# Eight-core attention and gated MLP block: softmax weights of three token chunks transposed by DMA instead of by TensorE

## The edit

For chunks 1 to 3 of the kernel's own count (the second to the fourth) the eight TensorE transposes of a unit and the VectorE copy behind them are gone. SyncE issues one DMA transpose of the unit's 128x1024 bf16 weights from eb into at, once VectorE has divided them and TensorE has used the at buffer for the last time. ScalarE waits for that transfer before it writes the eb buffer again, and TensorE's AV waits for it. Chunk 0 keeps the old path. The layout of at changes so that both paths write it contiguously. The division of the unit before now stands right behind the maximum in VectorE's order in all chunks; before, in chunks 1 to 3, it came one beat later. Two residual loads and bias additions of a chunk are placed four beats later. TensorE gets matmuls whose product nobody reads: 6 and 4 around the first KV group, 7 and 5 around the last transpose of the first chunk's normalized tiles.

```diff
@@ class Attn, slot
-            if 0 <= k - 2 < NU:
+            if self.c == 0 and 0 <= k - 2 < NU:
                 put("AT", u - 2)
...
             if 0 <= k - 1 < NU:
-                self.due = u - 1
-
-        def settle(self):
-
-            if self.due is not None:
-                put("norm", self.due)
-                self.due = None
+                put("norm", u - 1)
+                if self.c > 0:
+                    put("ATD", u - 1)
@@ project
         if c > 0 and t < 2:
-            later(2, lambda: put("x0", c, t + 2))
-            later(7, lambda: put("bias", c, t + 2))
+            later(6, lambda: put("x0", c, t + 2))
+            later(11, lambda: put("bias", c, t + 2))
@@ chunk loop
             tick()
-            if beat % 3 == 1:
-                att.settle()
@@ tensor_program
+            def busy(n, out, rhs):
+
+                for _ in range(n):
+                    t.matmul(out, identB[:, :], rhs, start=True, stop=True)
+
@@ KV
+                        if c == 0 and k == 4:
+                            busy(6, bank(3), xbuf(0)[:, 0, :])
...
                     mm.then_inc(full[b], 1)
+                    if c == 0:
+                        busy(4, bank(3), xbuf(0)[:, 0, :])
@@ AV
-                    t.wait_ge(free[7], got(("AT", u + 1), 7))
+                    if u < NU:
+                        t.wait_ge(free[7], got(("AT", u + 1), 7))
+                    else:
+                        for uu in (u, u + 1):
+                            t.wait_ge(d_at[uu % NAT], at_loads(uu))
@@ x2T
+                    if (c, ti) == (0, NTC - 1):
+                        busy(7, bank(4), wp_sb[:, 0, 0:512])
                     t.wait_ge(s_out, out_n["LN1", c, ti])
...
+                    if (c, ti) == (0, NTC - 1):
+                        busy(5, bank(4), wp_sb[:, 0, 0:512])
@@ scalar_program, softmax
                     s.wait_ge(s_max, u + 1)
+                    if u - NE >= NU:
+                        s.wait_ge(d_at[(u - NE) % NAT], at_loads(u - NE))
@@ sync_program
+                elif kind == "ATD":
+                    u = step[1]
+                    y.wait_ge(s_norm, u + 1)
+                    old = (u - NAT) // 2 * 2
+                    y.wait_ge(full[4], got(("AV", old), 4))
+                    y.dma_start_transpose(
+                        at_sb[:, u % NAT, :, :, :, :].rearrange("p h a b w -> p (h a b) w"),
+                        e_sb[:, u % NE, :, :].rearrange("p x w -> p (x w)")
+                    ).then_inc(d_at[u % NAT], 16)
```

More of the change, by code:

```diff
@@ L102, in __init__ @@
         def __init__(self, c):
-            self.u0, self.k, self.due = NU * c, 0, None
+            self.c, self.u0, self.k = c, NU * c, 0
         def done(self):
@@ L326, in build_program @@
         e_sb = sb("eb", [128, NE, 4, WIN], BF16)
-        at_sb = sb("at", [128, NAT, 4, WIN], BF16)
+        at_sb = sb("at", [128, NAT, 2, 2, 2, 128], BF16)
         identB = sb("identB", [128, 128], BF16)
@@ L378, in build_program @@
         d_st = [sem(f"dst{r}") for r in range(NRB)]
+        d_at = [sem(f"dat{r}") for r in range(NAT)]
         d_last = [sem(f"dlast{n}") for n in range(2)]
@@ L383, in got, with at_loads @@
             return turn[use, b] + 1
+        def at_loads(u):
+            return 16 * sum(1 for v in range(NU, u + 1) if v % NAT == u % NAT)
         def x0_loads(c, t):
@@ L503, in tensor_program @@
                             for wt in range(2):
-                                off = h * 512 + cc * 256 + wt * 128
+                                off = h * 512 + wt * 256 + cc * 128
                                 mm = t.transpose(
@@ L521, in tensor_program @@
                                     bank(4)[h * 64:(h + 1) * 64, half * 256:(half + 1) * 256],
-                                    vt_sb[:, 2 * w + cc, :], at_sb[:, uu % NAT, 2 * h + cc, :],
+                                    vt_sb[:, 2 * w + cc, :], at_sb[:, uu % NAT, h, :, cc, :],
                                     start=cc == 0, stop=cc == 1, tile_position=(0, h * 64))
@@ L665, in vector_program @@
                     v.tensor_copy(
-                        at_sb[:, u % NAT, :, :],
-                        bankB(7)[:, 0:1024].rearrange("p (x w) -> p x w", x=4)
+                        at_sb[:, u % NAT, :, :, :, :].rearrange("p h a b w -> p (h a b w)"),
+                        bankB(7)[:, 0:1024]
                     ).then_inc(free[7], 1)
```

## The computation

```python
q = x @ q_w.T                      # 1024 -> 16 heads of 64
kv = x @ kv_w.T                    # one key and one value head, 64 each
attn = einsum('bhnwd,bnud->bhnwu', qb, kb) * SCALE   # windows of 256 tokens
attn = softmax(attn, axis=-1)
out = einsum('bhnwu,bnud->bhnwd', attn, vb)
x = _layernorm(x + out @ proj_w.T + proj_b)
gate, up = x @ wg.T, x @ wu.T      # 1024 -> 3072, int8 weights times 1/127
x = _layernorm(x + (silu(gate) * up) @ wd.T)
```

## The kernel as it stood

| | |
|---|---|
| median of 3 runs | 738.45 us |
| profiled execution, own time | 738.9 us |
| its span on the slowest core | 737.1 us |
| TensorE matmul busy | 710.0 us, 96% |
| VectorE / ScalarE / GpSimd busy | 400.7 / 249.9 / 102.7 us |
| share of TensorE in the chain that ended last | 88% |
| mean granted TensorE clock, the 8 cores | 0.991 to 0.996 |

### One profiled run, no edit

One profiled execution on the slowest core, in us unless ns is written; L12 is line 12 of the kernel. 1 busy time (PEld: TensorE's weight loads), 2 busy tenths in 40 slices (PEclk: granted clock), 3 DMA queues, 4 the chain that ended last, 5 costly groups with the idle time before them and its releaser, 6 DMA issues.

```text
span 737.1 us, 12030 instructions; the slowest of 8 cores (733.6 to 737.1 us)
## 1 busy us (share of the span) xinstructions
PE 710.0 (96%) x4072; PEld 337.6 (46%) x4072; DVE 400.7 (54%) x821; ACT 249.9 (34%) x731; POOL 102.7 (14%) x204
## 2 busy tenths in 40 slices
PE   5999988999999999999999999999999999999996
PEld 3444443444445444444444444444444444444442
DVE  0577854777686233777674334877673324433223
ACT  1465632454452112444442113445351202111012
POOL 6002001112011001112011011111110002111000
PEclk9999999999999999999999999999999999999999
DMA  8999802435444102636244014437144105444011
GB/s 129 172 188 291 293 30 115 144 115 152 135 130 147 39 29 95 220 116 188 70 143 144 28 58 177 139 119 193 52 146 122 59 28 189 154 143 144 1 58 57
DMA packets 23674, 91.21 MB, mean 124 GB/s; under 512 B 2624, under 2 KB 2624, under 8 KB 22592
## 3 DMA queue, kind: packets, MB, share of 16 engines
q0 software_dynamic: 18864, 73.67, 36.1%
q1 hardware_dynamic: 4608, 16.52, 5.9%
q10 hardware_dynamic: 144, 0.26, 0.1%
HBM read 62.39 MB, written 8.39 MB: 96 GB/s over the span
## 4 chain that ended last, share of the span: by engine, by line
PE 88%; DVE 6%; issue 3%; DMA 2%; ACT 1%; POOL 1%; DVEq 0%; ACTq 0%; POOLq 0%
PE ps L422 47%; PE ps L580 21%; PE ps L537 8%; PE ps L505 4%; PE ps L489 2%; PE ps L520 2%; DVE nm L646 2%; DMA hbuf<-wq 2%; PE ps L591 1%; DVE rb L608 1%; PE ps L547 1%; DVE eb L658 1%; PE ps L449 1%; ACT eb L776 1%; DVE at L665 1%
## 5 line engine op out<-in xcount | busy, mean ns | idle before, releaser
L422 PE MATMUL ps<-xb,wgu_sb 128*128 128x512 bf16 x1536 | 342.4, 380 | 1.2 <-DVE xb L680 1.2
L422 PEld LDWEIGHTS ps<-xb,wgu_sb 128*128 128x128 bf16 x1536 | 146.2, 98 | 181.8 <-issue 13.2
L776 ACT ACTIVATE eb<-ps,nm 128x256 bf16<-128x256 f32 x256 | 117.8, 472 | 140.9 <-DVE nm L646 140.9
L580 PE MATMUL ps<-wdres,hbuf 128*128 128x512 bf16 x720 | 159.0, 379 | 0.0
L689 DVE SCALAR_TENSOR_TENSOR tb<-tb,ps 128x512 f32<-128x512 f32 x96 | 65.7, 685 | 87.7 <-ACT tb L798 87.6
L580 PEld LDWEIGHTS ps<-wdres,hbuf 128*128 128x128 bf16 x720 | 69.7, 98 | 82.0 <-issue 0.6
L798 ACT ACTIVATE tb<-ps 128x512 f32<-128x512 f32 x96 | 57.1, 599 | 101.3 <-PE ps L422 100.8
L757 ACT ACTIVATE x2s<-rb,ln 128x1024 bf16<-128x1024 f32 x31 | 35.6, 1149 | 161.0 <-DVE ln L613 161.0
L865 POOL DMA_DIRECT2D wgu_sb<-wgu x96 | 53.7, 564 | 240.1 <-PE ps L422 236.4
L694 DVE SCALAR_TENSOR_TENSOR hbuf<-tb,ps 128x512 bf16<-128x512 f32 x96 | 66.0, 687 | 25.8 <-PE ps L422 20.6
L646 DVE TENSOR_REDUCE nm<-ps 128x4 f32<-128x1024 f32 x64 | 77.7, 1214 | 3.8 <-PE ps L489 3.8
(11 more groups left out here) (75 smaller groups left out, 336.8 us busy)
## 6 DMA issues: line engine op xcount, KB each, us to landing
wgu_sb<-wgu POOLq DMA_DIRECT2D x96, 512.0 KB, 3.6
rb<-xtm SPq DMA_DIRECT2D x16, 512.0 KB, 6.7
rb<-brep POOLq DMA_DIRECT2D x16, 512.0 KB, 6.1
y<-rb SPq DMA_DIRECT2D x15, 512.0 KB, 2.7
wdres<-wd POOLq DMA_DIRECT2D x3, 2048.0 KB, 16.3
hbuf<-wq POOLq DMA_DIRECT2D x8, 256.0 KB, 15.0
wpsb<-wp POOLq DMA_DIRECT2D x2, 1024.0 KB, 40.3
xb<-xfc POOLq DMA_DIRECT2D x2, 512.0 KB, 8.7
```

The lines of the kernel that those rows point to most:

```text
L422: last = t.matmul(out, lhs, rhs, start=i == 0, stop=i == len(pieces) - 1, tile_position=tpos)
L580: mm = t.matmul(bank(b + n)[:, 0:512], H_v[:, k, ti * 128:(ti + 1) * 128], wd_sb[:, k, n * 512:(n + 1) * 512], start=k == 0, stop=k == HC - 1)
L776: ex = s.activation(e_sb[:, u % NE, x, :], bank(b + h)[:, wt * 256:(wt + 1) * 256], AF.Exp, bias=nm_sb[:, u % 4, x:x + 1], accum_out=sums_ ...
```

## Measured

The edit cost 0.87% of the run time.

The changed kernel takes 745.37 us (median of 4 runs, 743.32 to 746.32) against 738.69 us before: ratio 1.0087, 95% interval 1.0075 to 1.0099, so it is slower by about 6.7 us. That is clear of the noise but under 2%, so with 2% as the mark for faster and slower it counts as the same. The ratios leave out disturbed executions, and where a median contains one, the other executions are given.

The account below looks back on a forecast made before the run. TensorE was taken to bound the kernel where the change acts. From 738.5 us: minus 29.2 for transposes, 1 for waits for divided weights, 2 for unread products, plus 3 for new waits, gives 709 us, range 701 to 729.

Parts of the forecast that it names:

- That TensorE bounds the MLP stretch, so that what leaves it shortens the end: Between 170 and 235 us TensorE is busy 63.95 of 65 us; time removed there shortens the end almost one for one.
- What the transposes cost on TensorE, put at 29.2 us: 48 of 64 units' transposes leave TensorE: 384 of 512 matmuls at 0.076 us each, a saving of 29.2 us.
- TensorE's waits for the divided weights, of which 1 us was counted: Most of these waits, 4.8 us in all, go where they lie in chunks 1 to 3; 1 us counted as saved.
- That a transpose has some 12 us and even twice 3.4 us hides, leaving 3 us of waits: From division to AV, about two slots hide each DMA transpose; queueing or slowed weight loads cost TensorE 3 us.
- The unread products, put at 2 us: At two lowered-clock stretches, 16 to 20 and 122 to 126 us, they save 2 us together, perhaps 1 at the latter.
- The strongest way to slower, a transpose of 7.5 us each that exceeds the slot: Each DMA transpose outlasts a 6 us slot, so 48 units hold TensorE 1.5 us each: 781 us; slower overall 0.13.

## Review

### Why the prediction was wrong

The prediction was 709 us, range 701 to 729, with 0.84 on faster; the kernel went from 738.69 to 745.37 us. The main cause: at five or six places on each core a DMA transpose lands too late, on the slowest core after up to 12.9 us, most of them because bias additions by DMA are in flight beside it; TensorE, which bounds the kernel, stands still for it (18.4 us in all on the slowest core) and then often runs for some microseconds at the lower clock. With the same bias bytes copied instead of added, the kernel took 723.96 and 725.59 us, some 20 us less; with bias additions and residual loads both cut to 16 of 1024 columns, it took 717.68 to 719.52 us.

**That TensorE bounds the MLP stretch, so that what leaves it shortens the end: right.** Cores on which TensorE waits for no transpose span 713.3 us with bias additions and residual loads cut to 16 columns, and 713.1 us with the bias copied whole and not added. That is about 24 us less than the 737.1 us of the slowest core before.

**What the transposes cost on TensorE, put at 29.2 us: too much.** The prediction divided the group's busy time, 39.0 us, by 512. Neighbouring groups overlap in the array, so that a group's busy time counts the overlap too: in the kernel before, the busy times of all matmul groups add up to 740.1 us, where TensorE is busy for 710.0. For short groups between long ones, busy time over count is therefore not what one matmul costs. The chain of the kernel before shows the advance that the eight transposes of a unit cost, 0.45 us instead of 0.61 (L505 are the transposes, L489 the scores, L422 the gate and up matmuls):

```profile
137.84 0.45 PE ps L505 x8
138.28 0.32 PE ps L489 x4
138.61 5.29 PE ps L422 x24
```

48 units make 21.6 us, and the slot goes from 0.45 + 0.32 + 5.29 = 6.06 us to 5.61 us, as the starts of the runs of 24 matmuls in the changed kernel show (123.07, 128.68, 134.29 us). This alone would have missed by 8 us, still well on the faster side. TensorE's waits for the divided weights, of which 1 us was counted, were 3.1 us in chunks 1 to 3.

**That a transpose has some 12 us and even twice 3.4 us hides, leaving 3 us of waits: the step that failed.** The shortest landing, 3.0 us, and the median, 4.2 us, bear out the size. But the prediction took half the median landing of a residual load and looked at the mean DMA share, 0.48, where the places that matter are the few in a chunk at which a residual load, two bias additions and the weight loads are in flight close together. There the DMA share is above 1 (1.14 from 168 to 184 us on core 3), and a transpose took 12.28 us, three times the usual. The slack was also shorter than assumed: the transpose issued at 171.63 us was wanted at 180.86 (TensorE's product with the values, AV, started at 184.05 after a wait of 3.19), 9.2 us later. The prediction named this collision and priced it at 3 us in all; on the slowest core it took 18.4 us of waiting alone.

**What it did not see: the clock behind each wait.** Taking 713.3 us as the span of a core on which TensorE waits for no transpose, what is left of a core's span after TensorE's waits for the transposed weights (at) is in the main small where the mean clock stays high and large where it does not:

| core, changed kernel | span over 713.3 us | waits for at | rest | mean clock |
|---|---|---|---|---|
| 1 | 10.3 | 8.7 | 1.6 | 0.994 |
| 4 | 21.5 | 20.0 | 1.5 | 0.993 |
| 0 | 18.5 | 14.4 | 4.1 | 0.992 |
| 7 | 17.1 | 14.1 | 3.0 | 0.993 |
| 6 | 22.3 | 18.1 | 4.2 | 0.988 |
| 5 | 22.2 | 16.2 | 6.0 | 0.987 |
| 2 | 22.9 | 16.2 | 6.7 | 0.987 |
| 3 | 28.5 | 18.4 | 10.1 | 0.980 |

Core 4 waits longer than core 3 and still ends 7 us earlier. On core 3 the AV behind four of the five waits takes 1.06 us instead of 0.63, and the runs of 24 matmuls behind them (L420 gate and up, L596 down) take longer than 5.29 us:

```profile
185.11 7.58 PE ps L420 x24
...
344.35 6.48 PE ps L420 x24
...
509.44 7.55 PE ps L420 x24
...
565.16 7.00 PE ps L596 x24
```

In the first 2 us behind each of the five waits the clock reads 0.50 to 0.56, and later it returns to 1.00. From the start of AV to the end of the 24 matmuls it takes 8.64, 7.54, 7.54, 8.62 and 8.06 us there, and 5.85 us at full clock (145.51 to 151.36 us). That is 11.1 us more in all, where the rest to be explained is 10.1 us. The share of the lowered clock is read from these rows; it was not isolated in a run of its own.

**That only the slowest core counts** was not in the sum either. Between the fastest and the slowest core lie 18 us in one execution, and which core is last changes from run to run; before it was 3.5 us. The median spans of cores 0 to 3 and 4 to 7, 734.0 and 735.1 us, are no longer than before (735.6 and 735.3 us): the loss is that of the last core.

**The unread products, put at 2 us: nothing measurable.** With everything changed but the transposes, which went back to TensorE, the kernel took 738.76 us, ratio 0.9994 (0.9984 to 1.0004). The low clock at the first chunk boundary did go away (the first 8 matmuls took 1.89 us instead of 2.78), and yet the last chunk began only 0.5 us earlier. The earlier division and the later loads were in the same run, so by themselves they cost nothing measurable either, and the loss comes only with the DMA transposes.

**The strongest way to slower, a transpose of 7.5 us each that exceeds the slot: wrong in kind.** The throughput suffices, with a median of 4.2 us for a slot of 5.6 us. A few long ones were enough.

The sum by what was measured: 738.5 - 21.6 for the transposes, and about 2 us more for the waits that went with them, makes 715 us, which is 713.3 us and the 1.5 us by which an execution is longer than its span; the 2 us are what is left over and not measured apart. On the slowest core 18.4 us of waits and some 10 us behind them come on top.

What stays open is how the addition does it. How long it holds the DMA engines can be estimated from the packet time of GpSimd's queue on core 3, a share of the 16 engines' span: 38.8% of 741.8 us with the twelve additions, 36.3% of 720.5 us with copies, and 34.7% of 716.2 us with bias additions of 16 columns. By this estimate an addition of 512 KB takes about 3.3 us of all engines and a copy 1.1 us, what it delays on that queue included. The transposes come in packets of 256 bytes (53,312 packets under 512 bytes instead of 2,624), and no run told the work of the addition, the order of packets and their size apart. Why the same transposes are later on one core than on another was not found either.

### What to carry to other kernels

Before work moves from a busy engine to DMA, look at the DMA's fullest microseconds near each consumer, not at its mean share: list the transfers in flight there, and treat transfers that add to their destination as heavier than copies of the same size, here about three times by the estimate above. Give the consumer slack for the worst landing, since each late one on the bounding engine costs the wait and then often a lowered clock. Price what leaves TensorE by the advance in the chain, not by a group's busy time divided by its count, which counted a third too much here.

### What the runs showed of the hardware that was not expected

Bias transfers of 512 KB with addition held up the transposes and weight loads around them. On core 3 the transposes there landed in 9.4 us, and in 4.4 us next to the same bytes merely copied; the weight loads, which are issued on the same queue as the bias transfers, landed in 10.2 and 4.6 us. The residual load between them hardly changed (6.7 and 6.4 us).

The DMA transposes used the DMA engines less well than copies. The rows of queue q1, before and after, go from 16.52 MB and 5.9% of the 16 engines' span to 29.11 MB and 18.3%: 12.6 MB of transposes in 92 us of all engines, roughly 136 GB/s, where the plain transfers of that queue ran at 380 GB/s (16.52 MB in 43.5 us). This is an estimate, for it takes the plain transfers to have used as much after as before. It is not the load alone: half of the 256-byte packets on core 3 took 18 ns or less, 14 bytes per ns, and half of the 4,096-byte packets of that queue 162 ns or less, 25 bytes per ns. The Trainium skill, "Advanced Engine Details and Errata", section "X-Bar Transpose (TRN2)", says that transpose DMAs on TRN2 are as fast as regular ones; here the trace does not agree, and the measurement decides.

A wait of TensorE does not always cost its clock: on core 4 a wait of 3.31 us was followed by 7.3 us at a granted clock of 1.00, while a wait of 3.19 us on core 3 was followed by 0.50. Behind four waits of 2.97 to 3.40 us on core 4 the clock stayed at 1.00, and behind one of 7.05 us it fell to 0.50; on core 3 it fell behind all five, of 2.66 to 4.71 us. So the length of the wait alone does not tell.
